# A four-layer graph network on one core: record columns, the V load and the late products moved

## The diff under test

Of the 167 record columns 144 instead of 78 are written ahead of the gathers. The load of the finished table into `recs_i` no longer stands ahead of rebuild 0's later loads but behind its fifth row tile's. V is loaded once a rebuild, into the second half of `vv`, and ScalarE makes the rounded high half from it. The late products 0, 1 and 2, which stood behind rebuilds 3, 4 and 5 (counted from 0), stand behind 2, 3 and 5; the splitting of their weights and the stores move with them (those of product 3 stay at rebuild 6).

```diff
--- before.py
+++ after.py
@@ -66,9 +66,10 @@
 TILES = GROUPS * GT
 NPAD = TILES * 128
 FAR = 1 << 20
-SOON = 78
+SOON = 144
 NGB, NUB, NYB, NOH, NZX, NLW = 6, 5, 3, 4, 3, 4
 LATE_SET = (0, 0, 0, 0, 1, 0)
+BESIDE_BUILD = {2: 0, 3: 1, 5: 2, 6: 3}
 AHEAD = 3
 BESIDE = [[] for _ in range(GROUPS)]
 for n in range(AHEAD, 30):
@@ -801,22 +802,22 @@
                 turn_rows("x3T", i, z3[i])
 
             build(0)
+            build(1)
             ps = psum.take("sc")
             w.wait_ge(*V("scale"))
             w.wait_ge(*psum.empty("sc"))
             pe.matmul(ps[:, 0:3], smx[0:3, NREL:].broadcast_to([3, 128]), ident[0:3, 0:3], start=True,
                       stop=True).then_inc(*P.tick("sc"))
-            build(1)
             for i in range(5):
                 turn_x3(i)
-            build(2)
-            for i in range(5, NT):
-                turn_x3(i)
-            for r in range(3, NBR):
+            for r in range(2, NBR):
                 build(r)
-                if r < 6:
+                if r == 2:
+                    for i in range(5, NT):
+                        turn_x3(i)
+                if r < 6 and r in BESIDE_BUILD:
                     for i in range(NT):
-                        late_unit(r - 3, i)
+                        late_unit(BESIDE_BUILD[r], i)
             for u, i in BEFORE:
                 late_unit(u, i)
 
@@ -1756,10 +1757,10 @@
                     add_u(r, i)
                     if i == 3 and r + 1 < NBR:
                         low_up(r + 1)
-                    if r == 1 and i == 0:
+                    if r == 1 and i == 9:
                         late_scales()
-                    if r >= 3 and 0 < i < 9:
-                        low_late(8 * (r - 3) + i - 1)
+                    if r in BESIDE_BUILD and 0 < i < 9:
+                        low_late(8 * BESIDE_BUILD[r] + i - 1)
                 if r in (1, 2):
                     for i in range(5 * r - 5, 5 * r):
                         turned_rows("x3T", i)
@@ -2191,7 +2192,7 @@
 
             def high_up(r):
                 w.wait_ge(*v_in[r % 2](r))
-                copy(vv[r % 2][:, 0, :, :], vv[r % 2][:, 0, :, :].bitcast(F32), "v", r)
+                copy(vv[r % 2][:, 0, :, :], vv[r % 2][:, 1, :, :].bitcast(F32), "v", r)
 
             high_up(0)
             for i in (0, 5):
@@ -2254,16 +2255,16 @@
                         normalise_x3(i)
                     if i == 2 and r + 1 < NBR:
                         high_up(r + 1)
-                    if r >= 3 and i < 8:
-                        high_late(8 * (r - 3) + i)
+                    if r in BESIDE_BUILD and i < 8:
+                        high_late(8 * BESIDE_BUILD[r] + i)
                     if r == 4:
                         bias_in_sums(i)
                 if r in (1, 2):
                     for i in range(5 * r - 5, 5 * r):
                         turned_rows("x3T", i, True)
-                if r in (3, 4):
+                if r in (2, 3):
                     for i in range(NT):
-                        put_late_y(r - 3, i)
+                        put_late_y(BESIDE_BUILD[r], i)
             for s in y_out:
                 s.at["last",] = s.n
 
@@ -2762,8 +2763,7 @@
             def load_up(r):
                 if r >= 2:
                     w.wait_ge(*P("y3", r - 2, 9, 1))
-                for t in range(2):
-                    sp.dma_start(vv[r % 2][:, t, :, :].bitcast(F32), VD[r].rearrange("m p d -> p m d")).then_inc(*v_in[r % 2].tick(r))
+                sp.dma_start(vv[r % 2][:, 1, :, :].bitcast(F32), VD[r].rearrange("m p d -> p m d")).then_inc(*v_in[r % 2].tick(r))
 
             def load_u(n):
                 r, i = n // NT, n % NT
@@ -2780,11 +2780,13 @@
             for n in range(NUB):
                 load_u(n)
             load_up(1)
-            for a in pt_put:
-                w.wait_ge(*a("last"))
-            w.wait_ge(*gi_out("gi"))
-            sp.dma_start(recs_i[:, :, :], PT.rearrange("(p a) f -> p a f", p=128)).then_inc(*recs_in.tick())
-            sp.dma_start(turns[:, :], GI).then_inc(*recs_in.tick("recs"))
+            def load_records():
+                for a in pt_put:
+                    w.wait_ge(*a("last"))
+                w.wait_ge(*gi_out("gi"))
+                sp.dma_start(recs_i[:, :, :], PT.rearrange("(p a) f -> p a f", p=128)).then_inc(*recs_in.tick())
+                sp.dma_start(turns[:, :], GI).then_inc(*recs_in.tick("recs"))
+
             w.wait_ge(*P("z3", 9, 1))
             for r in range(NBR):
                 for i in range(NT):
@@ -2792,11 +2794,13 @@
                         load_u(NT * r + i + NUB)
                     if i == 9 and r + 2 < NBR:
                         load_up(r + 2)
+                    if r == 0 and i == 4:
+                        load_records()
                     if r == 1 and i < 4:
                         load_late(i)
-                    if r >= 3:
-                        q = 8 * (r - 3)
-                        if i == 0 and r > 3:
+                    if r in BESIDE_BUILD:
+                        q = 8 * BESIDE_BUILD[r]
+                        if i == 0 and q > 0:
                             load_late(q + 3)
                         if 2 <= i < 6:
                             load_late(q + i + 2)
```

## What the kernel has to compute

```python
# third layer: attention with a low-rank in- and output
e = einsum('ehd,hd->eh', leaky(xl[src] + xr[dst]), att)
alpha = p / (denom[dst] + 1e-16)            # p = exp(e - m[dst])
x = layernorm(x2 + segment_sum(alpha * xl[src], dst) @ W_up)
# fourth layer
u = x @ root + bias
for r in range(8):
    mean_r = segment_mean(x[src] of the edges of type r, dst)
    u = u + mean_r @ weight[r]
z = concatenate([u, x]) @ w_gate + b_gate
x = layernorm(x + tanh(u) * z + x * (1 - z))
```

## Baseline

| what | value |
|---|---|
| time, median of 3 runs | 3189.25 us (3177.8 to 3195.79) |
| the profiled execution, its time and span | 3181.56 us, 3179.8 us |
| mean granted TensorE clock | 0.959 |
| busy share of PE, DVE, ACT, POOL | 91%, 55%, 33%, 58% |
| chain that ended last, by engine | PE 51%, DMA 15%, POOL 12%, DVE 9%, issue 9% |
| PE busy in 2000 to 2050 us, clock | 18.54 of 50 us, 0.62 |
| PE busy in 2200 to 2250, 2250 to 2300, 2300 to 2350 us | 44.49, 35.02, 34.98 of 50 us |
| clock in the same three stretches | 0.97, 0.83, 0.83 |
| DMA share in the same three stretches | 0.48, 0.70, 1.02 |
| vv<-VD | x14, 1024.0 KB each |

### Its profile

One profiled execution on the slowest core, in us unless ns is written; L12 is line 12 of the kernel. 1 busy time (PEld: TensorE's weight loads), 2 busy tenths in 40 slices (PEclk: granted clock), 3 DMA queues, 4 the chain that ended last, 5 costly groups with the idle time before them and its releaser, 6 DMA issues.

```text
span 3179.8 us, 42445 instructions
## 1 busy us (share of the span) xinstructions
PE 2896.0 (91%) x16497; PEld 1896.9 (60%) x16497; DVE 1760.8 (55%) x2947; ACT 1041.1 (33%) x1310; POOL 1854.2 (58%) x1677
## 2 busy tenths in 40 slices
PE   3799999999999998999999999499789999999787
PEld 3466667899889995444444444297565554333366
DVE  5588665652253345444444443386452237888887
ACT  0133223311121123222222221185353425666644
POOL 3788854545545541677767777465677204766643
PEclk8899999999999999999999999699889999999999
DMA  7686554442253334554545543445596648888822
GB/s 219 141 200 149 108 173 170 133 167 94 81 192 122 108 125 125 175 178 156 178 152 161 172 151 119 165 181 183 216 398 250 231 155 294 283 287 288 280 106 95
DMA packets 274283, 569.19 MB, mean 179 GB/s; under 512 B 87406, under 2 KB 110979, under 8 KB 272704
## 3 DMA queue, kind: packets, MB, share of 16 engines
q1 hardware_dynamic: 97354, 255.17, 23.2%
q0 software_dynamic: 93280, 139.03, 16.2%
q10 hardware_dynamic: 83448, 172.29, 15.1%
HBM read 415.10 MB, written 170.61 MB: 184 GB/s over the span
## 4 chain that ended last, share of the span: by engine, by line
PE 51%; DMA 15%; POOL 12%; DVE 9%; issue 9%; ACT 2%; SPq 1%; DVEq 0%; ACTq 0%; POOLq 0%
PE ps L429 31%; DMA EM<-ee,adr 6%; POOL EM L2427 4%; POOL gr L2437 4%; POOL gl L2437 3%; DVE yp L1775 3%; PE ps L536 3%; DMA yg<-YD,recs_i 3%; PE ps L796 2%; PE ps L794 2%; PE ps L795 2%; PE ps L434 2%; PE ps L490 1%; DMA PT<-rest_i 1%; PE ps L491 1%
## 5 line engine op out<-in xcount | busy, mean ns | idle before, releaser
L709 PE MATMUL ps<-sl,x 128*128 128x512 f16 (+1 forms) x1120 | 429.0, 383 | 22.2 <-ACT ue L2131 17.4
L429 PE MATMUL ps<-wb,xh 128*128 128x256 f16 (+1 forms) x2560 | 428.0, 274 | 8.3 <-DVE xl L1262 5.4
L710 PE MATMUL ps<-sl,x 128*128 128x512 f16 (+1 forms) x1120 | 428.7, 383 | 0.0
L711 PE MATMUL ps<-sl,x 128*128 128x512 f16 (+1 forms) x1120 | 428.2, 382 | 0.0
L2491 POOL DMA_INDIRECT yg<-YD,recs_i x204 | 260.8, 1278 | 274.2 <-DMA YD<-yo 149.9
L429 PE MATMUL ps<-wb,xl 128*128 128x256 f16 (+1 forms) x1280 | 350.3, 274 | 0.0
L2368 POOL DMA_INDIRECT T<-times,adr x167 | 282.0, 1689 | 91.4 <-issue 39.0
L1580 DVE TENSOR_TENSOR gl<-gl,gr 128x768 f32<-128x768 f32 (+1 forms) x56 | 53.4, 954 | 408.8 <-DMA gr<-XR,ei 408.8
L429 PEld LDWEIGHTS ps<-wb,xh 128*128 128x128 f16 (+1 forms) x2560 | 255.1, 101 | 38.0 <-DVE xl L1262 6.6
L1775 DVE SCALAR_TENSOR_TENSOR yp<-yg,recs_i,yp 128x1024 f16<-128x1024 f32 x204 | 251.8, 1280 | 31.9 <-ACT yp L2276 31.2
L2276 ACT ACTIVATE yp<-yg,recs_i 128x1024 f16<-128x1024 f32 x204 | 228.1, 1143 | 119.0 <-DMA yg<-YD,recs_i 109.2
(11 more groups left out here) (386 smaller groups left out, 6205.5 us busy)
## 6 DMA issues: line engine op xcount, KB each, us to landing
UD<-ue ACTq DMA_DIRECT2D x126, 256.0 KB, 2.9
uu<-UD SPq DMA_DIRECT2D x63, 512.0 KB, 6.8
YD<-yo ACTq DMA_DIRECT2D x63, 512.0 KB
rf<-in_L_gnn_weight ACTq DMA_DIRECT2D x112, 256.0 KB, 2.9
sw<-in_L_gnn_weight SPq DMA_DIRECT2D x112, 256.0 KB, 3.6
EM<-neg ACTq DMA_DIRECT2D x40, 625.0 KB
eb<-EM SPq DMA_DIRECT2D x9, 2500.0 KB, 9.4
vv<-VD SPq DMA_DIRECT2D x14, 1024.0 KB, 12.7
```

The lines of the kernel that those rows point to most:

```text
L429: i = pe.matmul(ap, l, r, start=(q == 0), stop=(q == len(pairs) - 1))
L709: pe.matmul(ps[0:r, :], high, t[:, 0, :], start=(k == 0), stop=False)
L710: pe.matmul(ps[0:r, :], high, t[:, 1, :], start=False, stop=False)
L711: i = pe.matmul(ps[0:r, :], low, t[:, 0, :], start=False, stop=(k == 7))
```

## Forecast, written ahead of the run

GpSimd with the landings of EM was to set the pace from the first gather to the last logit store, a starved TensorE afterwards. The terms +40 - 10 - 50 = -20 us gave 3169 us, range 3130 to 3205.

## On the chip

Slower: a run takes 0.57% more time than it did.

The changed kernel took 3202.5 us (median of 20 runs, 3190.0 to 3212.3); the kernel before took 3182.01 us over 20 runs (3166.78 to 3195.79). The ratio is 1.0057 with a 95% interval of 1.0042 to 1.0073: slower by some 18 us by the ratio and 20.5 us by the medians.

The account below looks back on a forecast made before the run.

Parts of the forecast that it names:

- +40 us for late gathers: GpSimd ahead of the gathers: 66 more stores overrun 79 us idle; gathers some 51 us later, first EM store 40.
- -10 us at the loads of the logits: Second eb load, which waited 26 us for the last UD stores, finds them nearer done: some 10 us return.
- -50 us at the rebuilds: Rebuilds 0 and 1, no longer held by SyncE's wait for records, could end 54 us earlier; 50 us taken.
- 16 us had been forecast: First EM store near 1321 us after a first gather at about 1305, instead of 28 us after it.
- a start near 2216 us: Start of rebuild 0 from which rebuilds 0 and 1 could end near 2281 instead of 2335 us.
- the 119 us that the forecast had counted: Rebuilds 0 and 1 in the kernel before: from a start near 2216 us to an end near 2335.
- 32 us each: Rebuilds 0 and 1 after the change, where transfers let them; a rebuild takes 29.3 us.
- counted at nothing: Moved late products: same work for TensorE, only room for transfers, so no time counted.
- The strongest way to the other side: Gathers' delay whole at +51 us, nothing back at eb, only 30 us back at the rebuilds: about 3210 us.

## Review

### Why the prediction was wrong

The prediction was 3169 us with a range of 3130 to 3205 us, from +40 us for late gathers, -10 us at the loads of the logits and -50 us at the rebuilds. (GpSimd stores the attention logits into the table EM; TensorE's relation products go to UD; a rebuild takes those of one relation, adds a product with V and stores Y.) The time, 3202.5 us, lies inside the range, but on the other side of the kernel before: slower by 0.57% where faster was forecast. The 3169 us started from 3189 us, the median of three runs of the kernel before; over 20 runs that kernel took 3182.0 us.

**The main cause.** The change writes 144 instead of 78 record columns ahead of GpSimd's attention gathers. GpSimd had 79 us idle there, and 66 more stores 1.9 us apart need 125 us; so all gathers, and the logits with them, come late. The first gather no longer waits for its input: the stores run right up to it (idle 0.31 us ahead of it instead of 78.88). With the column count alone put back to 78 and everything else of the change kept, the kernel took 0.9992 of before; with 110 columns, which fit, 0.9944; with 144 columns and nothing else of the change, 1.0040. The whole change took 1.0057.

**The delay, forecast at +40 us, was +30 us.** In the four profiles with 144 columns the last EM store starts at 2042.4 us on average, in the three with 78 or 110 at 2012.5. Against the one profile of the kernel before (2018.3) it is +24 us on average, from +14 to +30. The step was right in kind: the first EM store came 17 us after the first gather instead of 28 us, as VectorE was done with its weights by then (16 us had been forecast), and nothing was made up later, since the 167 EM stores took 728 to 737 us in all of them. It was too large because the stores began at 1014.2 to 1018.5 instead of 1022.7 us and followed each other 1.90 to 1.93 us apart in those executions.

**The return of 10 us at the second logit load did not come: 0 us.** The second load had waited 26 us behind the first for the last stores into UD, and the prediction took these to be nearer done once the logits were late. But the last UD store starts 26.2 us after the last EM store in the kernel before (2044.5 and 2018.3) and in both profiles after (2058.7 and 2032.5, 2071.1 and 2044.9). ScalarE's program explains it: in the last group it waits for the last edge batch and computes the exponentials of the first logits before it puts out the second half of that group. The wait hangs on the logits themselves and moves with them. Reading the order of ScalarE's program ahead of the prediction would have shown this.

**The return of 50 us at the rebuilds was 12 us, and this is the step that turned the sign.** In the kernel before, SyncE's loads waited until 2274 us for the last record stores, with rebuild 0's later rows behind them; this wait did go, but three assumptions on what it would return failed. First, rebuild 0 was given a start near 2216 us; the trace of before has its first V product at 2237.4 us, because VectorE makes V's low half only after its work on the attention layer's output rows (2235.1 us). In the kernel before (duration min/median/max in ns, first and last start in us):

```profile
L429 PE MATMUL ps<-vv,gsh x560: 389/396/793, 2237.4 to 2637.7; 128*128 128x512 f32 x168, 128*98 128x512 f32 x19
...
L1686 DVE TENSOR_TENSOR vv<-vv x7: 2284/2293/2420, 2235.1 to 2543.3; 128x2048 fp32r<-128x2048 f32 x7
```

Rebuilds 0 and 1 had lasted 97 us there, not the 119 us that the forecast had counted. Second, they were to take 32 us each; they took 79 us together (2250.7 to 2329.6 us), 15 us more. With the wait for the records gone, the slowest stores of Y took 11.0 and 13.3 us to land, the DMA share was 0.83 and 0.96 in the two stretches from 2250 to 2350 us, and ScalarE waited for one of only three output tiles to come free. So the pair gained 18 us. Third, the moved late products had been counted at nothing, yet rebuilds 2 to 6 with them lost 6 us of it (309.0 against 303.0 us), as the first late weights, which are now needed inside rebuild 2, were still being loaded: two waits of 8.4 and 8.7 us in the chain. With 144 columns alone, V loaded twice and the late products where they were, the rebuilds gained the same 12 us. That is not because the other parts did nothing, but because they cancel in these profiles: from the first to the last V product it was 400.3 us in the kernel before, 388.0 with 144 columns alone and 380.6 with the late products put back and the rest of the change kept, so the single V load and the moved table load were worth some 7 us here, and the moved late products took them back (387.9).

**The sum, with what was measured:** +30 - 0 - 12 = +18 us; measured +18 (ratio) to +20.5 us (medians). Nothing is missing behind the rebuilds: from the last V product to the end it was 542.1 us in the kernel before and 541.4 and 541.7 us in the two profiles of the whole change. That the sum meets the ratio to the microsecond is chance, as with the +24 us against the kernel before alone it is +12 us, and the last EM store of one kernel differed by 12 us between two executions; the sign is safe by the timed runs. The strongest way to the other side that the prediction named had the delay of the gathers whole, nothing back at the loads of the logits and only 30 us back at the rebuilds. The second of these came true; the gathers' delay (38 us on average for the first gather) shrank to 30 us at the last logit, and even less came back at the rebuilds.

**What the trace calls a store.** A record store shows as 0.98 us busy, yet the next begins 1.9 us after it; in the kernel after GpSimd sat 80.5 us idle ahead of 45 of the 144 stores until an earlier one had landed, and the first of them, at 1014.63 us, landed 4.29 us after its start. The pace, not the duration, was the right measure, and the prediction used it. The Trainium skill, page "Perfetto Trace Analysis", section "DMA Instruction — SWDGE (GPSIMD)", says that the profiler ends such an instruction when its descriptors are generated, not when the data is moved; these rows agree.

**What stays open.** How much the moved late products cost in timed runs: with them put back the ratio was 1.0035 (1.0017 to 1.0053), with an interval that overlaps that of the whole change. The single V load and the moved table load were not run apart from each other. Why the same kernel's GpSimd chain ended 12 us apart in two executions, perhaps on two chips, was not looked into. And why 110 columns were timed 0.5% faster than 78 the profiles show only in part.

### What to carry to other kernels

Before work is moved into an engine's idle gap, multiply its count by its pace (start to start, landings included) and compare with the gap; up to the gap it was free here (0.9944 with 110 columns), beyond it it delayed everything in that engine's order (1.0057 with 144). A gap ahead of a serial chain is also a buffer: once it was filled, the work before it on that engine joined the chain that set the end, back to the first record store (near 1015 us) in all four profiles with 144 columns, and to the transfers before it in three of them. And when a wait is removed, take the start of what it held from its first instruction in the trace, and ask which resource paces it next; here some 21 us of the expected return had never been there, since rebuild 0 could not have started earlier, and some 15 us more met a nearly full DMA share and a ring of three output tiles. Work that only changes its place deserves a price as well: its loads come due earlier, which cost some 6 us here.

### What the runs showed that was not expected

- The kernel after varied along its GpSimd chain: its last EM store started at 2032.5 us in one execution and at 2044.9 us in another, and the two spans were 15.6 us apart. One profile would have been taken for "no difference" (spans 3179.8 and 3180.0 us) while 20 timed runs on each side showed 0.57%.
- The stretch from the first to the last EM store was nearly independent of what else changed: 736.5, 728.2, 734.2, 730.5, 732.3, 736.6 and 735.6 us in the seven profiles (the kernel before; the whole change, twice; the change with 78 and with 110 columns; 144 columns alone; the late products put back).
